# A transformer layer with latent attention and soft experts: another order of operations on four engines in the attention stage

**Profile.** The page is one execution under the profiler, slowest core; times in us unless marked ns, Lnnn a source line. Parts: engine busy times, 40 slices in busy tenths (PEclk is TensorE's granted clock), DMA queues, the critical chain, the costliest instruction groups (busy, mean ns, idle before and its releaser), DMA issues. The chain is left out here.

```text
span 937.9 us, 17383 instructions
## 1 busy us (share of the span) xinstructions
PE 843.3 (90%) x6404; PEld 614.1 (65%) x6404; DVE 761.3 (81%) x1068; ACT 442.5 (47%) x891; POOL 416.0 (44%) x409
## 2 busy tenths in 40 slices
PE   2687888888898888887999999999999999999987
PEld 2576777777777777655566666666666766667653
DVE  5566777877888878655999999999967889988884
ACT  3335656656666656645333333343354534444420
POOL 3657777767777777723554554445520000000000
PEclk9779999999999999999999999999999999999999
DMA  6345544444454454430072000000000000000000
GB/s 164 98 138 174 140 138 141 143 139 140 135 143 139 139 141 141 138 107 2 1 190 39 1 1 0 1 1 1 1 1 1 1 12 12 12 3 9 12 11 23
DMA packets 50990, 66.46 MB, mean 71 GB/s; under 512 B 6745, under 2 KB 39865, under 8 KB 50777
## 3 DMA queue, kind: packets, MB, share of 16 engines
q1 hardware_dynamic: 50010, 65.08, 24.8%
q10 hardware_dynamic: 896, 0.26, 0.2%
HBM read 42.12 MB, written 23.07 MB: 69 GB/s over the span
## 5 line engine op out<-in xcount | busy, mean ns | idle before, releaser
L477 POOL TENSOR_TENSOR e<-e,rden_d 128x1024 f32<-128x1024 f32 x64 | 122.6, 1916 | 119.3 <-DVE rden_d L834 119.3
L616 ACT ACTIVATE pt<-score 128x768 f32<-128x768 f32 x128 | 103.4, 808 | 114.6 <-PE score L1163 104.4
L899 DVE TENSOR_REDUCE mx<-score 128x6 f16<-128x768 f32 x128 | 122.8, 959 | 24.1 <-PE score L1179 23.3
L916 DVE TENSOR_TENSOR prod<-sums,rope 128x512 f32<-128x512 f32 x128 | 87.9, 687 | 52.1 <-PE sums L1148 50.1
L1108 PE MATMUL sums<-e,xn 128*128 128x512 f32 x256 | 121.1, 595 | 1.1 <-DVE raw L870 0.8
L599 ACT ACTIVATE e<-score 128x1024 f32<-128x1024 f32 x64 | 65.5, 1023 | 98.5 <-PE score L1093 98.5
L494 POOL TENSOR_SCALAR_AFFINE_SELECT pt<-pt 128x512 f32<-128x512 f32 x128 | 81.3, 636 | 59.0 <-ACT pt L616 59.0
L1175 PE MATMUL score<-mask,identb 128*128 128x256 bf16 x256 | 72.5, 283 | 26.2 <-DVE mx L899 22.6
L511 POOL TENSOR_TENSOR rl<-rot,rh 128x512 f16<-128x512 f32 x64 | 74.3, 1161 | 45.4 <-DMA rope_d<-rl 38.1
L1163 PE MATMUL score<-qs,ks 128*128 128x128 f16 x768 | 64.5, 220 | 26.4 <-DMA qs<-mT 25.1
L503 POOL TENSOR_TENSOR rot<-prod 128x512 f32<-128x512 f32 x64 | 81.6, 1275 | 1.7 <-DVE prod L916 1.7
(11 more groups left out here) (228 smaller groups left out, 2044.5 us busy)
## 6 DMA issues: line engine op xcount, KB each, us to landing
ks<-rope_d SPq DMA_DIRECT2D x96, 128.0 KB
qs<-rope_d SPq DMA_DIRECT2D x96, 128.0 KB
rope_d<-rh SPq DMA_DIRECT2D x64, 128.0 KB
rope_d<-rl SPq DMA_DIRECT2D x64, 128.0 KB
ks<-content_d SPq DMA_DIRECT2D x96, 32.0 KB
qs<-content_d SPq DMA_DIRECT2D x96, 32.0 KB
content_d<-ch SPq DMA_DIRECT2D x16, 128.0 KB, 4.3
content_d<-cl SPq DMA_DIRECT2D x16, 128.0 KB, 6.0
```

The source lines that it names most:

```text
L477: pool.tensor_tensor(w, w, rden_d[:, u % 2, :].unsqueeze(2) .broadcast_to([128, HALF_E, SLOTS]), ALU.mult).then_inc(scaled, 1)
L616: act.activation(pt[:, (u // 2) % 2, at:at + 2, :], score[:, 0:2, 0:384], ACT.Exp, scale=SCALE).then_inc(exp_done, 1)
L899: dve.tensor_reduce(mx[:, half, :, at:at + 3:2].rearrange("p b e -> p e b"), score[:, 2:4, 0:384].rearrange("p e (b t) -> p e b t", b=3), ...
L916: dve.tensor_tensor(prod[side][:, c % 2], proj_of(9 * b + m).rearrange("p (a t) -> p a t", a=2), rope[:, :, :], ALU.mult).then_inc(proj_re ...
```

**Old kernel.**

| | before |
|---|---|
| time, median of 3 (lowest to highest) | 943.28 us (941.94 to 945.15) |
| the profiled execution: time, span | 939.64 us, 937.9 us |
| TensorE busy | 843.3 us, 90% of the span |
| VectorE busy | 761.3 us, 81% |
| ScalarE busy | 442.5 us, 47% |
| GpSimd busy | 416.0 us, 44% |

**Reference program.**

```python
# x: (16, 256, 128) float32
def attention(x):                                   # 16 heads, content width 8, rotary width 32
    kv_c = rmsnorm(x @ W_kv) * g_kv                 # rank 32
    q_c = x @ W_q                                   # rank 64
    k = concat(heads(kv_c @ W_kdec, 8), rope(heads(x @ W_krope, 32)))
    q = concat(heads(q_c @ W_qdec, 8), rope(heads(q_c @ W_qrope, 32)))
    v = heads(kv_c @ W_vdec, 8)
    attn = softmax(where(causal, q @ k.T * 40 ** -0.5, -inf))
    return merge(attn @ v) @ W_o

def soft_experts(x):                                # 64 experts of 32 slots
    logits = (x @ phi_w.T + phi_b).reshape(16, 256, 64, 32)
    D, C = softmax(logits, axis=3), softmax(logits, axis=2)
    X = tanh(layernorm(clip(einsum('tznp,tzd->npd', D, x), -33000, 65000)))
    Y = einsum('npd,ndH->npH', X, expert_w) + expert_b[:, None]
    return einsum('tznp,npH->tzH', C, Y)

x = x + attention(layernorm(x))
x = x + soft_experts(layernorm(x))
```

**Patch.** ScalarE: `maxima_out` of the second half moves to the head of slot 0, before the content projection's copy and the exponentials; `normalise` of the layer norm ahead (and the cast of the key weights at the start) moves from the end of slot 7 to slot 0, between that copy and the exponentials. VectorE: the low parts of the query latents, the sum for the root and the shift of the second layer norm move from slot 3 to slot 4, behind the reduce of that slot. TensorE: in slots 2 and 6 the next projection chunk goes ahead of the second scores. At the start, the gains are loaded first, and the preparation of the content weights of the keys (`keys_content`) moves from before the first slots to slot 5 of step -2, with that of the queries; the weights wait in the other product buffer.

```diff
--- before.py
+++ after.py
@@ -125,7 +125,7 @@
 
 
         prod = [sb(f"prod{i}", [128, 2, 2, T]) for i in range(2)]
-        early = prod[0][:, :, :, :].rearrange("p a b t -> p (a b t)")
+        early = prod[1][:, :, :, :].rearrange("p a b t -> p (a b t)")
         craw = early[:, 0:384].rearrange("p (a c) -> p a c", a=3)
         cgain = early[:, 384:640].rearrange("p (a c) -> p a c", a=2)
 
@@ -332,7 +332,7 @@
             return (-1, s + 2) if s < 6 else (0, s - 6)
 
 
-        LATE = ()
+        LATE = (2, 6)
 
 
         def unit_heads(u):
@@ -564,12 +564,12 @@
             @block.scalar
             def _(act):
                 for i in range(4):
+                    act.dma_start(gain[32 * i:32 * i + 32, :], g_kv).then_inc(few_loaded, 16)
+                for i in range(4):
                     act.dma_start(craw[32 * i:32 * i + 32, 1:3, :], w_kcv).then_inc(few_loaded, 16)
                 act.wait_ge(first_loaded, 32)
                 act.activation(wlh[:, 0:QR], wqkv[:, 0:QR], ACT.Copy)
                 act.activation(wlh[:, QR:], wqkv[:, :], ACT.Copy).then_inc(latents_cast, 1)
-                for i in range(4):
-                    act.dma_start(gain[32 * i:32 * i + 32, :], g_kv).then_inc(few_loaded, 16)
 
                 def prepare():
                     act.wait_ge(wq_in, 32)
@@ -645,18 +645,24 @@
                     for s in range(8):
                         if s == 4 and has[0]:
                             maxima_out(k, par, 0)
+                        if s == 0 and has[-1]:
+                            maxima_out(k - 1, 1 - par, 1)
                         if s == 0 and has[1]:
                             wait(act, proj_done, 9 * (k + 1) + CONTENT + 1)
                             wait(act, content_lo, k + 1)
                             act.activation(cf[:, :], proj_of(9 * (k + 1) + CONTENT),
                                            ACT.Copy).then_inc(proj_read, 1)
+                        if s == 0 and has[2]:
+                            wait(act, xT_ps, k + 2)
+                            normalise(lambda i: xn[:, i, :], k + 2, rstd, nb, nb1_ready, xn_ready)
+                        if s == 0 and k == -2:
+                            act.wait_ge(wk_in, 16)
+                            act.activation(wkh, raw[:, 0:1024], ACT.Copy).then_inc(wk_cast, 1)
                         if s == 7 and has[-1]:
                             wait(act, pv_done, 4 * k)
                             wait(act, o_ps, k - 1)
                             act.activation(accs[:, :], acc[:, :], ACT.Copy).then_inc(accs_ready, 1)
                         exps(s)
-                        if s == 0 and has[-1]:
-                            maxima_out(k - 1, 1 - par, 1)
                         if s == 0 and has[1]:
                             wait(act, proj_read, 9 * (k + 1) + CONTENT + 1)
                             wait(act, content_out, 32 * (k + 1))
@@ -727,12 +733,6 @@
                             act.wait_ge(phi_ps, j + 1)
                             act.activation(high[:, 512 * j:512 * j + 512], proj[:, :],
                                            ACT.Copy).then_inc(high_ready, 1)
-                        if s == 7 and has[3]:
-                            wait(act, xT_ps, k + 3)
-                            normalise(lambda i: xn[:, i, :], k + 3, rstd, nb, nb1_ready, xn_ready)
-                        if s == 7 and k == -3:
-                            act.wait_ge(wk_in, 16)
-                            act.activation(wkh, raw[:, 0:1024], ACT.Copy).then_inc(wk_cast, 1)
                         u = tile_at(k, s)
                         if u is not None:
                             tile(u)
@@ -799,8 +799,10 @@
                     setup.link(ins)
                     setup.link(dve.tensor_copy(wkcv[:, :, :], cgain[:, :, :]))
                     for r in (32, 96):
-                        dve.tensor_tensor(wkcv[r:r + 32, :, :], cgain[r:r + 32, :, :],
-                                          wkcv[r:r + 32, :, :].bitcast(F32), ALU.subtract)
+                        ins = dve.tensor_tensor(wkcv[r:r + 32, :, :], cgain[r:r + 32, :, :],
+                                                wkcv[r:r + 32, :, :].bitcast(F32), ALU.subtract)
+                    ins.then_inc(weights_ready, 1)
+                    dve.wait_ge(weights_ready, 1)
 
                 def rotary_weights():
                     dve.wait_ge(wk_cast, 1)
@@ -814,12 +816,10 @@
                     dve.wait_ge(loaded, 16 * LOADS)
                     dve.wait_ge(cast, 7)
                     for c in range(2):
-                        ins = dve.tensor_tensor(content_order(wqcl)[:, :, :, :, c],
-                                                content_raw[:, :, :, :, c],
-                                                content_order(wqch)[:, :, :, :, c].bitcast(F32),
-                                                ALU.subtract)
-                    ins.then_inc(weights_ready, 1)
-                    dve.wait_ge(weights_ready, 1)
+                        dve.tensor_tensor(content_order(wqcl)[:, :, :, :, c],
+                                          content_raw[:, :, :, :, c],
+                                          content_order(wqch)[:, :, :, :, c].bitcast(F32),
+                                          ALU.subtract)
 
                 dve.memset(pairs(ks[0]), MINUS_ONES).then_inc(filled, 1)
                 dve.memset(pairs(qs[0]), 0.0).then_inc(filled, 1)
@@ -939,6 +939,21 @@
                     for s in range(8):
                         if s != 0 and has[0]:
                             maxima(s)
+
+
+                        if s == 4 and has[2]:
+                            wait(dve, qh_ready, k + 3)
+                            wait(dve, ssum_ready, k + 3)
+                            dve.tensor_tensor(lq[par][64:128, :], pre[64:128, T:2 * T],
+                                              lq[par][64:128, :].bitcast(F32),
+                                              ALU.subtract).then_inc(ql_ready, 1)
+                            dve.tensor_scalar(skv[:, :], ssum[:, :], float(KVR * RMS_EPS), None,
+                                              ALU.add).then_inc(skv_ready, 1)
+                        if s == 5 and k == -2:
+                            queries_content()
+                            keys_content()
+                        if s == 4 and has[-2]:
+                            shift_of(nb2, moments2, rstd2, rstd2_ready, k - 1, nb2_ready)
                         if s == 0 and has[-2]:
                             wait(dve, o_ps, k - 1)
                             heads = post[:, :].rearrange("p (h a) -> p h a", a=16)
@@ -969,18 +984,6 @@
                                               ALU.add).then_inc(x2_ready, 1)
                             wait(dve, x2_ready, k - 1)
                             stats_of(k - 2, stats2, c_ln2)
-                        if s == 3 and has[2]:
-                            wait(dve, qh_ready, k + 3)
-                            wait(dve, ssum_ready, k + 3)
-                            dve.tensor_tensor(lq[par][64:128, :], pre[64:128, T:2 * T],
-                                              lq[par][64:128, :].bitcast(F32),
-                                              ALU.subtract).then_inc(ql_ready, 1)
-                            dve.tensor_scalar(skv[:, :], ssum[:, :], float(KVR * RMS_EPS), None,
-                                              ALU.add).then_inc(skv_ready, 1)
-                        if s == 3 and k == -2:
-                            queries_content()
-                        if s == slot(k, 3) and has[-2]:
-                            shift_of(nb2, moments2, rstd2, rstd2_ready, k - 1, nb2_ready)
                         if s == 5 and has[3]:
                             if k + 3 < 2:
                                 dve.wait_ge(x_first, 16)
@@ -1015,7 +1018,6 @@
                                           ALU.subtract)
                         dve.tensor_tensor(wll[:, QR:], wqkv[:, :], wlh[:, QR:].bitcast(F32),
                                           ALU.subtract).then_inc(latents_ready, 1)
-                        keys_content()
                 steps(step)
                 for u in range(len(WITH), TILE_STEPS):
                     tile(u)
```

**Forecast.** The prediction took TensorE to bound the attention stage. From 943.3 us it subtracted 24 us for the orders (1.6 us a batch times 15) and 2 us for the start, giving 917 us, range 902 to 934.

**Outcome.** The kernel now needs 0.66% less time.

The kernel after takes 937.93 us (931.41 to 941.09, 9 executions) where the kernel before takes 943.28 us: a ratio of 0.9934, with a 95% interval of 0.9916 to 0.9952. It is faster by 0.7%, where 2.8% had been forecast; the time lies above the range of 902 to 934 us.

The account below looks back on a forecast made before the run.

Parts of the forecast that it names:

- TensorE sets the pace.: Attention stage, 105 to 400 us: TensorE busy most of the time, losing about 3.0 us a batch to two waits.
- most of 1.6 us a batch from the transfer of the maxima: Slots 2 and 6: earlier maxima copy and projection ahead of second scores remove most of TensorE's 1.6 us a batch wait.
- about 1 us from the reduce: Slot 4: VectorE's reduce going first returns about 1 us of TensorE's 1.16 us wait, less a later projection read's share.
- net 1.6 us a batch, 24 us: Steady batches: gains from the new orders less ScalarE's charge, 1.6 us a batch times 15, is 24 us.
- The charge of 1 us for the normalisation: ScalarE, slot 0: normalisation (0.88 us) now before the exponentials, with what follows it, costs 1 us a batch.
- The start, 2 us of some 7: Kernel start: VectorE's weight preparation moves behind the first batches' products but still precedes the projections; 2 of some 7 us counted.
- The way to slower: Slots 0 to 2: ScalarE's queue becomes the pace, 0.5 us a batch more, 951 us; chance of slower 0.04.

Follow-up runs that it names:

- the steady part of the change alone: The kernel after with the start put back (gains loaded last, content weights prepared before the first slots), all other orders as after: 940.43 us, 1.0004 of before.

**Why the prediction was wrong.**

The main cause of the outcome: the period of a batch is set by SyncE's transfer queue and not by TensorE, so waits taken out of TensorE's way came back as other waits. With 12 of that queue's 34 transfers a batch left out, the kernel after took 909 us instead of 938. Of the 5.35 us gained, the start of the change alone accounts for 2.5 to 3.4 us (measured on two chips); whose the rest is stays open.

**"TensorE sets the pace."** This first step failed. TensorE lost 19.7 us to the transfer of the maxima and 17.3 us to VectorE's reduce in 295 us, and both were taken for causes. They were slack: the batches could not come faster than the queue that stores the rotary rows in DRAM, waits until they have landed and loads them into the score stacks. In the kernel before that queue waited 81.3 of 295 us for its own stores and 3.1 us for all other engines. With the 12 fetches of content rows a batch left out from the third batch on, the kernel after took 909 us and not 938; with eight transfers of 512 bytes a batch added it took 993 us. That also rules out the bytes, 64 KB in all, as what counts. The period of a batch was 24.13 us before and 24.30 us after in the profiled executions. In five more profiles with all of the queue's transfers and nothing added, old orders and new, it lay between 23.95 and 24.23 us: the scatter is as wide as any difference between the orders.

On the wait for landing, the Trainium skill says (DMA: Bandwidth & Descriptors, "Two DMAs through the same engine are not ordered") that the issuing engine has to wait for the first transfer's completion before it issues one that reads the data. This kernel does so, and its traces price it: 81.3 us of 295. The Trainium skill (Perfetto Trace Analysis, "What "DMA-bound" means") names an issuing engine whose track is solid with transfers as one way to be bound. The trace agrees in part: in the kernel before the track is issues for 195 of 295 us and waits for its own transfers for most of the rest.

**The sum for the orders: most of 1.6 us a batch from the transfer of the maxima, about 1 us from the reduce, less 1 us for ScalarE; net 1.6 us a batch, 24 us.** For the orders alone the sum came near. With the content fetches left out of both kernels, they took 930.95 and 909.08 us. If the start is worth 2.5 to 3.4 us there too, which was not run, the orders were worth about 19 us where 24 had been forecast, once the queue let them. That this is so near is partly luck, for the terms do not match: with the fetches left out and the old orders, TensorE lost only 4.1 us in 295 to the maxima's transfer (0.3 us a batch and not 1.6) and 22.9 us to the reduce, and with the new orders none and 12.2 us. So the transfer's 1.6 us was for the most part an effect of the queue. With the queue as it is the orders were worth nothing that could be measured: the steady part of the change alone gave 1.0004 of before (0.9988 to 1.0020). In the kernel after the wait for the reduce fell from 17.3 to 2.1 us, and 12.5 us for ScalarE's copy of the content projection came in its place; GpSimd's and ScalarE's waits for their store buffers grew by 29.7 and 21.1 us.

**The charge of 1 us for the normalisation.** With the normalisation alone put back to slot 7 the kernel took 938.5 us (0.9946 of before), as the kernel after (937.9 us, 0.9934). It cost nothing that could be measured here, which fits ScalarE not being the pace. What it would cost with the queue relieved was not tried.

**The start, 2 us of some 7.** The size was about right. TensorE's first projection of the normalised input came 7.5 us earlier (10.78 for 18.27), the queue's first store of rotary rows 3.6 us earlier (23.83 for 27.42), and the start of the change alone, put on the kernel before, gained 3.4 us on one chip and 2.5 us on another. So what counted is most of what the pacing queue starts earlier, which the prediction did not look at.

**The way to slower**, in which ScalarE becomes the pace of slots 0 to 2, the freed waits come back as waits for exponentials and the time is 951 us, came true in one part only. Freed waits did come back, but as 12.5 us for a copy of ScalarE's and not for exponentials, and the time did not rise.

What could have been read before: the queue's own waits, 81.3 us for its own stores and 3.1 us for everyone else. The page of the profile leaves the issuing of transfers out of its busy shares, and the DMA engines were only about half busy (0.50 in the stretch), so neither pointed at it.

**What to carry to other kernels.**

When an engine looks like the pace because it is busy nine tenths of a stage, ask of every engine, the transfer queues too, what it waits for: the one that waits for hardly anyone but its own work is the first suspect. If it is the pace, waits on the other engines are slack, and a reorder there moves them about. A test that takes a part of the suspected queue's work away, on both kernels, tells whether it is the pace, what the reorder is worth and what hides it. And a change at the start counts in so far as it starts the pacing queue earlier.

**What the runs showed of the hardware.**

Issue time did not go with the bytes. In SyncE's queue a store of 128 KB took 0.52 us to issue (`rope_d<-rh`), a fetch of 32 KB 0.30 us, and a transfer of 512 bytes from DRAM to DRAM 0.59 us (medians). The transfers of 512 bytes landed 2.4 us after their issue at the median.

Some small operations of VectorE took longer while GpSimd worked. Four scalings of the content weights took 3.13 us in the kernel before, while GpSimd filled the stacks (12.85 to 16.5 us), and 0.78 us in the kernel after, where GpSimd was idle beside them. The shift of the second layer norm, 0.15 us at the median, took 1.14 us in the kernel before, from 229.13 us, beside a GpSimd subtraction that ran from 229.09 for 1.16 us:

```profile
229.09 1.16 POOL L511 TENSOR_TENSOR rl<-rot,rh 128x512 f16<-128x512 f32 x1
229.13 1.14 DVE L936 SCALAR_TENSOR_TENSOR nb<-moments,rstd 128x2 f32<-128x2 f32 x1
```

The trace of before holds more than this one case. Nine of its 32 shifts (of both layer norms) began within 0.05 us after a subtraction of this kind had begun; all nine took 1.13 to 1.14 us and ended within 0.02 us after it. In the kernel after no shift begins that close behind such a subtraction, and none beside one took over 0.15 us. That GpSimd's work is the cause was not tested.
